# Block attention: normalised exponentials, and turns of the value products that accumulate

## What was changed

The exponentials are multiplied by the reciprocal of their sum before the value products are made. The products of both units of a block go to one store, each pair `(s, t)` with its 128 columns side by side in the order query head, key group, element. For each row `s`, TensorE turns the `s + 1` pieces of 128 columns into the same PSUM region, accumulating: 36 turns a block. The sums of a unit, their bank, and the evictions of them are gone. The projection's weight rows are loaded in the new order of heads by four transfers. The products of a block wait until the turns of the block before it are done; the residual of a block moves ahead by one unit, and some steps of ScalarE and TensorE change places.

```diff
+        def value_to(par, t):
+            at = 4 * UNIT + (t * S - t * (t - 1) // 2) * D
+            return room(prod, at, (S - t) * QH, G, HD)[:, :, 2 * par:2 * par + 2, :].rearrange("p m l d -> p l m d")
+
+        def values_from(s, t):
+            at = 4 * UNIT + (t * S - t * (t - 1) // 2 + s - t) * D
+            return prod[:, at:at + D]
...
+                if n == "wproj":
+                    for q in range(QH):
+                        sp.dma_start(C[n][q * G * HD:(q + 1) * G * HD, :], src.rearrange("(g q d) o -> q g d o", g=G, q=QH)[q]).then_inc(W["consts_in"], 16)
...
             def values_of_unit(u):
                 h, par = u // 2, u % 2
                 dve.wait_ge(W["s_exp"], u + 1)
-                wait_past(dve, "unit_kept", u - 1)
                 V.tensor_reduce(ssum[par], sc2[par], AX_X, ALU.add).then_inc(W["s_sum"], 1)
+                dve.wait_ge(W["s_sum"], u + 1)
+                V.reciprocal(srcp[par], ssum[par]).then_inc(W["s_rsum"], 1)
+                dve.wait_ge(W["s_rsum"], u + 1)
+                V.tensor_tensor(sc2[par], sc2[par], srcp[par].unsqueeze(3).broadcast_to([P, 2, S * QH, S]), ALU.mult).then_inc(W["s_norm"], 1)
                 if u in POOL_UNITS:
-                    dve.wait_ge(W["s_sum"], u + 1)
-                    V.reciprocal(ssum[par], ssum[par]).then_inc(W["s_rsum"], 1)
                     return
-                wait_past(dve, "pv_ready", u - 1)
+                dve.wait_ge(W["s_norm"], u + 1)
+                if h:
+                    dve.wait_ge(W["turned"], turn_of("b", h - 1, 1)[0])
                 dve.wait_ge(W["v_placed"], h + 1)
...
-            def keep_unit(u):
...
             for u in range(2 * TT):
                 if u + 1 < 2 * TT:
                     scores_of_unit(u + 1)
-                if u >= 4 and u % 2 == 0:
-                    residual(u // 2 - 2)
+                if u >= 3 and u % 2:
+                    residual(u // 2 - 1)
                 values_of_unit(u)
-                if u:
-                    keep_unit(u - 1)
...
-            def value_sums(u):
...
             def turn_block(h):
-                pe.wait_ge(W["unit_kept"], 2 * h + 2)
+                units_made(pe, 2 * h + 2)
                 for g in range(2):
-                    turn("b", h, g, block_out[:, h % 2])
+                    k, dst = turn_of("b", h, g)
+                    wait_past(pe, "turn_kept", k - 2)
+                    for s in range(g * TT, (g + 1) * TT):
+                        for t in range(s + 1):
+                            i = M.matmul(dst[:, s % TT * P:(s % TT + 1) * P], values_from(s, t), C["identf"][:], is_transpose=True, start=(t == 0), stop=(t == s))
+                    i.then_inc(W["turned"], 1)
...
-                pool.wait_ge(W["s_exp"], u + 1)
-                pool.wait_ge(W["pv_ready"], u - 1)
+                pool.wait_ge(W["s_norm"], u + 1)
+                pool.wait_ge(W["turned"], turn_of("b", h - 1, 1)[0])
```

More of the change, by code:

```diff
@@ L40 @@
 PIECES = [("qkv", h, j) for h in range(TT) for j in reversed(range(S // 2))]
-PIECE_BANK, VALUE_BANK, SUM_BANK = 2, 3, 4
+PIECE_BANK, VALUE_BANK, PIECE_BANK_2, UNIT_BANK = 2, 3, 6, 4
 PROJ_GROUPS = [(5, 0, 3), (6, 3, 6), (7, 6, 8)]
@@ L161, in build @@
         bT = room(flat, 4096, S * P)
-        block_out = room(flat, 5120, 2, S, D)
         less0, only0 = room(flat, 7168, P), room(flat, 7296, P)
@@ L194, in build, with from_key @@
         UNIT = S * (S + 1) // 2 * QH * HD
-        def from_key(kind, par, t):
+        def from_key(par, t):
             at = (t * S - t * (t - 1) // 2) * QH * HD
-            return room(prod, (2 * kind + par) * 2 * UNIT, 2, UNIT)[:, :, at:at + (S - t) * QH * HD]
+            return room(prod, par * 2 * UNIT, 2, UNIT)[:, :, at:at + (S - t) * QH * HD]
+        def value_to(par, t):
[4 more added lines that the diff above has]
+            return prod[:, at:at + D]
         grid = 2 * S * S * QH
@@ L227, in build @@
         bank = [banks[:, i * T:(i + 1) * T] for i in range(8)]
-        smax = bank[VALUE_BANK][:, S * G * HD:S * G * HD + 2 * S * QH].rearrange("p (l m) -> p l m", l=2)
+        smax = bank[UNIT_BANK][:, 0:2 * S * QH].rearrange("p (l m) -> p l m", l=2)
+        srcp = [bank[UNIT_BANK][:, (1 + i) * 2 * S * QH:(2 + i) * 2 * S * QH].rearrange("p (l m) -> p l m", l=2) for i in range(2)]
         names = """first_in consts_in filled folds_made scaled_made wz_ready wz_kept lat_ready lat_kept wx_ready wx_kept
@@ L233, in build @@
             moments spread_done dev_done off_done zb_done zb_part xn_done turned turn_kept piece_ready piece_kept ratio_done
-            qk_prod qk_score s_max s_diff s_exp s_sum s_rsum v_placed pv_prod pool_pv pv_ready unit_kept
+            qk_prod qk_score s_max s_diff s_exp s_sum s_rsum s_norm v_placed pv_prod pool_pv
             proj_ready h1_done proj_read spread2_done dev2_done off2_done z2_done row_of_logits
@@ L250, in wait_past @@
                 eng.wait_ge(W[name] if isinstance(name, str) else name, count)
-        n_first, n_consts = 16 * len(first), 16 * len(later)
+        n_first, n_consts = 16 * len(first), 16 * (len(later) + QH - 1)
         chunks = [(i, min(T, CAP - i)) for i in range(0, CAP, T)]
@@ L271, in piece_bank @@
         def piece_bank(k):
-            return (PIECE_BANK, SUM_BANK)[k % 2] if k < S else PIECE_BANK
+            return (PIECE_BANK, PIECE_BANK_2)[k % 2] if k < S else PIECE_BANK
         def bank_free(k):
@@ L320, in _ @@
             for n, src in later.items():
-                sp.dma_start(C[n][:], src).then_inc(W["consts_in"], 16)
+                if n == "wproj":
+                    for q in range(QH):
+                        sp.dma_start(C[n][q * G * HD:(q + 1) * G * HD, :], src.rearrange("(g q d) o -> q g d o", g=G, q=QH)[q]).then_inc(W["consts_in"], 16)
+                else:
+                    sp.dma_start(C[n][:], src).then_inc(W["consts_in"], 16)
             sp.wait_ge(W["empty_made"], 1)
@@ L470, in scores_of_unit @@
                     dve.wait_ge(W["qk_prod"], S * u + S - t)
-                    i = V.tensor_reduce(sc[:, :, t * QH:, t], from_key(0, par, t).rearrange("p l (m d) -> p l m d", d=HD), AX_X, ALU.add)
+                    i = V.tensor_reduce(sc[:, :, t * QH:, t], from_key(par, t).rearrange("p l (m d) -> p l m d", d=HD), AX_X, ALU.add)
                 i.then_inc(W["qk_score"], 1)
                 dve.wait_ge(W["qk_score"], u + 1)
-                dve.wait_ge(W["v_placed"], max(1, (u + 1) // 2))
                 V.tensor_reduce(smax, sc, AX_X, ALU.max).then_inc(W["s_max"], 1)
@@ L492, in values_of_unit @@
                 for t in range(S):
-                    i = V.tensor_tensor(from_key(1, par, t).rearrange("p l (m d) -> p l m d", d=HD),
+                    i = V.tensor_tensor(value_to(par, t),
                                         sc2[par][:, :, t * QH:, t].unsqueeze(3).broadcast_to([P, 2, (S - t) * QH, HD]),
@@ L576, in _ @@
                     scores_of_unit(u + 1)
-                if u >= 4 and u % 2 == 0:
-                    residual(u // 2 - 2)
+                if u >= 3 and u % 2:
+                    residual(u // 2 - 1)
                 values_of_unit(u)
-                if u:
-                    keep_unit(u - 1)
             dve.wait_ge(W["consts_in"], n_consts)
             V.tensor_scalar(ebase1[:], C["ebase"][:], 1.0, None, ALU.add)
-            residual(TT - 2)
             spreads(0, TT - 1, "mean2", "dev2", "spread2_done")
@@ L587, in _ @@
             centred(0, TT - 1)
-            keep_unit(2 * TT - 1)
             choices(0, TT - 1, 1)
@@ L807, in _ @@
             M.transpose(bank[5][:, D:2 * D], C["wproj"][:], C["identf"][:]).then_inc(W["lat_ready"], 1)
+            pe.wait_ge(W["piece_kept"], S)
             M.matmul(bank[6][:, 0:D], less0, C["wq"][:], start=True, stop=False)
@@ L888, in project_v @@
                     pe.wait_ge(W["ao_done"], earlier[-1] + 1)
-                elif V_BANK[s] == SUM_BANK:
-                    pe.wait_ge(W["unit_kept"], 2 * TT)
-                    pe.wait_ge(W["piece_kept"], len(PIECES))
+                elif V_BANK[s] == UNIT_BANK:
+                    pe.wait_ge(W["s_norm"], 2 * TT)
                 else:
@@ L895, in project_v @@
                 project_heads(s, bank[V_BANK[s]], 3).then_inc(W["v_ready"], 1)
-            value_sums(0)
             project_rows(2, (1, 0))
-            value_sums(1)
             turn_normed(0)
@@ L902, in _ @@
             turn_block(0)
-            value_sums(2)
+            project_rows(3, (3, 2))
             project_block(0)
-            project_rows(3, (3, 2))
-            value_sums(3)
             project_rows(3, (1, 0))
@@ L909, in _ @@
             turn_block(1)
-            value_sums(4)
+            turn_normed(2)
             project_block(1)
-            turn_normed(2)
-            value_sums(5)
             turn_normed(3)
             turn_block(2)
-            value_sums(6)
             project_block(2)
-            value_sums(7)
             turn_block(3)
```

(17 more changed lines are left out.)

## The computation

```python
scores = jnp.einsum('bgqsd,bgtd->bgqst', qb, kb) * scale
scores = jnp.where(causal, scores, jnp.finfo(scores.dtype).min)
attn = jax.nn.softmax(scores, axis=-1)
ao = jnp.einsum('bgqst,bgtd->bgqsd', attn, vb)
ao = jnp.transpose(ao.reshape(B, NH, S, HD), (2, 0, 1, 3)).reshape(S, B, H)
proj = jnp.einsum('sbh,oh->sbo', ao, proj_weight)
h1 = hidden_states + proj
```

## Baseline

| what | before |
| --- | --- |
| median of 3 runs | 404.99 us |
| time of the profiled execution: span | 403.0 us |
| DVE busy | 367.4 us (91%) |
| PE busy | 300.0 us (74%) |
| POOL busy | 248.8 us (62%) |
| ACT busy | 175.8 us (44%) |
| DVE on the chain that ended last | 67% |
| PE on that chain | 13% |

### Profiler output for the unedited kernel

The page is one execution under the profiler, slowest core; times in us unless marked ns, Lnnn a source line. Parts: engine busy times, 40 slices in busy tenths (PEclk is TensorE's granted clock), DMA queues, the critical chain, the costliest instruction groups (busy, mean ns, idle before and its releaser), DMA issues.

```text
span 403.0 us, 5161 instructions
## 1 busy us (share of the span) xinstructions
PE 300.0 (74%) x1734; PEld 237.3 (59%) x1734; DVE 367.4 (91%) x499; ACT 175.8 (44%) x388; POOL 248.8 (62%) x268
## 2 busy tenths in 40 slices
PE   0846989495974473636267999999999999999890
PEld 0744567374663372236156679687779669668740
DVE  4999899979697999999999999999899999996666
ACT  2657383734172721110011667557672756561050
POOL 2397881892000577777773785587797777775271
PEclk9959899797896856959569899999999989999996
DMA  7599980000000111111113943213331321111936
GB/s 198 139 213 199 279 254 2 2 0 1 2 0 0 33 54 48 53 53 55 53 53 103 297 109 115 68 54 100 93 101 46 114 72 54 39 54 48 339 104 182
DMA packets 53719, 38.09 MB, mean 95 GB/s; under 512 B 5497, under 2 KB 50366, under 8 KB 53694
## 3 DMA queue, kind: packets, MB, share of 16 engines
q1 hardware_dynamic: 49086, 28.25, 28.0%
q0 software_dynamic: 4608, 9.51, 7.0%
HBM read 16.55 MB, written 21.20 MB: 94 GB/s over the span
## 4 chain that ended last, share of the span: by engine, by line
DVE 67%; PE 13%; issue 11%; ACT 5%; POOL 2%; DMA 2%; DVEq 0%; POOLq 0%; ACTq 0%
DVE prod L305 13%; DVE prod L297 12%; DVE score L651 12%; PE banks L831 4%; DVE stat L404 3%; DVE score L471 3%; POOL expert_rows L1420 2%; DVE score L638 2%; DVE hsum L675 2%; PE banks L992 2%; DVE hmax L669 2%; DVE prod L493 2%; PE banks L769 1%; DVE xn_all L526 1%; DVE flat L508 1%
## 5 line engine op out<-in xcount | busy, mean ns | idle before, releaser
L1392 POOL DMA_INDIRECT slot_rows<-rows_all,scatter_at x64 | 62.9, 982 | 60.5 <-DVE scatter_at L625 41.3
L1420 POOL DMA_INDIRECT expert_rows<-flat,to_at x80 | 79.8, 998 | 24.8 <-issue 20.9
L305 DVE TENSOR_TENSOR prod<-score,banks 128x2048 f32<-128x2048 f32 x32 | 70.9, 2268 | 3.5 <-PE banks L992 3.5
L992 PE MATMUL banks<-c_identf,prod 128*128 128x128 f32 x512 | 61.0, 282 | 13.2 <-DVE prod L305 13.2
L992 PEld LDWEIGHTS banks<-c_identf,prod 128*128 128x128 f32 x512 | 59.4, 147 | 14.3 <-DVE prod L305 14.3
L1355 POOL TENSOR_TENSOR prod<-rows_all,block_kv 128x64 f32<-128x64 f32 (+3 forms) x64 | 48.6, 794 | 16.1 <-ACT block_kv L1123 16.0
L297 DVE TENSOR_TENSOR prod<-banks,qkv_h 128x2048 f32<-128x2048 f32 x24 | 53.8, 2283 | 0.5
L651 DVE TENSOR_REDUCE score<-prod 128x512 f32<-128x4096 f32 x12 | 53.0, 4420 | 0.4
L962 PE MATMUL banks<-flat 128*128 128x512 f32 (+1 forms) x96 | 38.9, 550 | 4.4 <-ACT flat L1269 2.2
L856 PE MATMUL banks<-wx,qkv_h 128*128 128x128 f32 x192 | 31.8, 330 | 9.2 <-ACT qkv_h L1142 7.7
L831 PE MATMUL banks<-prod,c_identf 128*128 128x448 f32 (+7 forms) x128 | 37.8, 452 | 0.0
(11 more groups left out here) (196 smaller groups left out, 496.1 us busy)
## 6 DMA issues: line engine op xcount, KB each, us to landing
slot_rows<-prod SPq DMA_DIRECT2D x20, 264.0 KB, 7.9
flat<-slot_rows SPq DMA_DIRECT2D x16, 264.0 KB, 3.4
expert_rows<-prod SPq DMA_DIRECT2D x8, 512.0 KB, 6.0
flat<-expert_rows SPq DMA_DIRECT2D x8, 512.0 KB, 9.0
xn_all<-in_x SPq DMA_DIRECT2D x4, 512.0 KB, 4.8
flat<-in_w SPq DMA_DIRECT2D x16, 128.0 KB, 2.2
out<-rows_all SPq DMA_DIRECT2D x7, 256.0 KB, 3.2
expert_rows<-flat,to_at POOLq DMA_INDIRECT x80, 2.2
```

Of the source, the lines that this page charges most:

```text
L305: return eng.tensor_tensor(value_pair(a // 2)[:, a % 2, :].rearrange("p (g h d) -> p g h d", g=H, h=H), p.rearrange("p h g -> p g h").unsq ...
L992: i = M.matmul(head_bank(s, p)[:, a * P:(a + 1) * P], value_pair(p)[:, a % 2, g * D:(g + 1) * D], C["identf"][:], is_transpose=True, start ...
L1392: Q.indirect_dma_start(slots_d, bass.IndirectOffsetOnAxis(ap=scatter_at[:, k, n:n + 1], axis=0), z2x[:, h, s, part], None, element_offset= ...
L1420: Q.indirect_dma_start(expert_d, bass.IndirectOffsetOnAxis(ap=to_at[:, e % 3, a:a + 1], axis=0), ye[:, e % 2, a, :], None).then_inc(ye_out ...
```

## Expected

VectorE was taken to bound the stretch; removed work and waits save at most 8 us, but new waits move the last residual from 118.25 to near 121 us, so the end moves by 3 us: 408 us, range 400 to 414.

## Measured

Slower: a run takes 2.7% more time than it did.

The changed kernel takes 415.02 us (median of 4 runs, 414.59 to 415.28), against 404.11 us for the kernel before in the same comparison: ratio 1.0274, 95% interval 1.0236 to 1.0311. It is slower. Ratios here leave disturbed runs out and medians do not, and the kernel before varies from run to run (402.58 to 410.75 us over all comparisons), so a ratio can differ from the quotient of two medians by up to 0.9%.

The account below looks back on a forecast made before the run.

Parts of the forecast that it names:

- Busy time: VectorE, value stage: 6.5 us of evictions removed against 5.5 us of normalising products; saves 1 us, with waits at most 8.
- Length of the turns: TensorE, each block's 36 accumulating turns: some 4 us at the slow rate, the rest fast, 6.6 us estimated.
- The fear that they all run at the slow rate: TensorE's turns: 9 us for 36, 2.4 us more for each of four blocks, about 418 us; slower by over 2%: 0.13.
- The reason for the cost: Both units of a block share one store, so the next block's products wait for 36 turns of the last.
- The first waits: VectorE, ahead of the next block's products: the first wait for turns should cost about 2.6 us.
- The chain through GpSimd: From unit 5's products through block 2's turns and residual to the last residual: starts near 121 us, was 118.25.
- The routing choices: VectorE, ahead of the last residual: some 7.5 us of work that fits into the last gap.
- What follows: After the last residual: the end moves by 3 us and everything behind it follows on VectorE.

## Review

### Why the prediction was wrong

Each of the four blocks of tokens (0 to 3) is made as two units (0 to 7), and a block's residual is the step of VectorE that adds the block's projection.

The main cause of the slower time is that the change moves the residual of each block ahead by one unit in VectorE's list, where it has to wait for a projection that is not there yet and holds up the products and normalised exponentials that TensorE and GpSimd wait for. The changed kernel took 415.02 us against 404.11. With only the residuals put back it took 406.93 us, 8.1 less; and the kernel before with that move alone took 416.60 us, a ratio of 1.0319 (1.0265 to 1.0373) where the whole change has 1.0274. The second cause is that the turns of the first two blocks stand behind other turns in TensorE's list: with these moved ahead as well the kernel took 400.46 us, a ratio of 0.9935 (0.9907 to 0.9963). The second cost, 6.5 us there, is larger than the 2.8 us that were left, so this kernel is faster than the one before.

The prediction was 408 us, range 400 to 414, with 79% on a time within 2%. The direction of the estimate was right, its size, 3 us, was not, and the range missed by 1 us.

- Busy time. It said that sixteen evictions of value sums, 404 ns each, go and eight normalising products of some 688 ns come. They took 687 ns each; right. The 6.9 us of waiting for the value sums went too; right, and it did not decide anything, as 15.0 us of other waits took its place.
- Length of the turns. It estimated 6.6 us for the 36 accumulating turns of a block. They took 5.02, 4.13, 6.03 and 6.86 us. Right within what matters. The fear that they all run at the slow rate, 9 us a block, did not come true.
- The reason for the cost. It blamed the one store of products, which makes a block wait for the turns of the block before. This step failed as the main cause: with a second store the kernel still took 414.17 us, because VectorE's waits moved from the products to the residuals (4.53, 3.10 and 3.39 us). The prediction had the residual's new place in its walk, but not as the cause and with no price of its own; it never asked what the time would be with that line left where it was.
- The first waits. For VectorE it put 2.6 us ahead of block 1's products and named none ahead of block 2's; they were 5.17 and 2.56 us. This term was mis-sized by 5.1 us. The turns were to start about when their products were there. In fact block 0's products ended at 48.26 us and the turns began at 54.55, because the turns of another block stand before them in TensorE's list and waited for ScalarE, which in turn had waited for VectorE's products. With the turns moved ahead alone the wait of 5.17 us was gone and the kernel took 410.24 us, 4.8 less. With the residuals put back alone the wait of 2.56 us was gone.
- The chain through GpSimd. GpSimd makes the value products of units 5 and 6. The prediction had unit 5's products end near 97 us, the turns of block 2 near 104, unit 7's products near 113 and the last residual start near 121. Measured: 103.6, 109.7, 119.0 and 126.97. The order of the chain was right. The walk was 6.6 us early at its first station, of which the two waits just named make up 5.1 us by their size, and the later ones carry about 6 us of it. The routing choices, said to take 7.5 us and to fit into the last gap, took 7.9 (119.02 to 126.92) and filled it. That is most of the 7 us between the 408 forecast and the 415 measured. GpSimd stood idle for 10.49 us there, waiting for VectorE to normalise unit 5, work that VectorE reached only behind the scores of unit 6 and block 1's residual. Normalising earlier alone brought the kernel to 410.74 us.
- What follows. It let the time behind the last residual stay as it was. That time grew by 1.5 us, since ScalarE's 16 activations slid in front of the last block's square root (VectorE waited 1.33 us for it).

TensorE's granted clock is lower in the changed kernel, 0.841 as its mean against 0.882, and one might blame it. It does cost something: the 36 turns of block 3 began at a granted clock of 0.50 and took 6.86 us, where block 1's, at 1.00 from 81 us on, took 4.13. But it does not decide between the kernels: with the residuals back the mean was 0.841 too, at 406.93 us, the fastest kernel of all had 0.846, and the slowest, with the residuals' move alone, 0.868.

### What to carry to other kernels

Where engines work through lists of their own, the place of a step in the list has a price apart from what the step costs: ask of each step moved ahead whether its input is there when the engine reaches it, and who is waiting for what now stands behind it. Price every moved line on its own, even one that looks like a mere adjustment to the real change; here the moved line alone cost 11.5 us in the kernel before (spans of 414.5 and 403.0 us), and the real change with its lists in a good order ran 0.65% under the kernel before (whether that kernel would gain as much from a like order was not tried). And when a wait for a buffer is taken away, look at what the engine waits for next; if it is the same producer, little is won: 0.9 us here.

### What the hardware showed that was not expected

TensorE's clock rose in a stretch of turns alone. The windows of the kernel after, core 0 (stretch, its length, busy time and count of PE, PEld, DVE, ACT, POOL, then the granted clock as a share of 2.4 GHz):

```profile
117.00:119.00 2.00, 0.00 (x0) 0.00 (x0) 2.00 (x8) 0.00 (x0) 0.00 (x0) 0.50 0.00 0
...
123.00:124.00 1.00, 1.00 (x6) 1.00 (x5) 0.90 (x4) 0.00 (x0) 0.00 (x0) 0.50 0.00 0
124.00:125.00 1.00, 1.00 (x8) 1.00 (x7) 0.93 (x4) 0.00 (x0) 0.00 (x0) 0.66 0.00 0
125.00:126.00 1.00, 1.00 (x11) 1.00 (x10) 0.93 (x3) 0.02 (x1) 0.00 (x0) 1.00 0.00 0
```

TensorE was idle at 117 to 119 us, at 1.2 GHz, and the stretches left out are at 0.50 too; from 119.08 to 125.78 it ran only block 3's accumulating turns, and from 125 us on these ran at 2.4 GHz. (A count takes in what reaches over the edges of its stretch, so it is no rate.) The turns of block 2, from 103.69 us on, show the same: 0.50 up to 107 us, 1.00 from 108. The Trainium skill says of transposes, under "TensorE: Matmul & The Clock Gate", Part 4, that the full clock does not engage for them, as they do not count as busy in the same way; the durations it gives are for bf16. For these turns of 4-byte data the measurement says otherwise, and it decides. By the page all 36 would have stayed slow, which I estimate at 8.9 us from the 1.97 us that eight other turns took at 0.50 (88.17 us); block 3's took 6.86.

A short VectorE product with both operands in SBUF takes longer while GpSimd works. It is the residual's first product, 128x64, in the kernel before and then in the kernel after:

```profile
90.31 2.60 DVE L523 TENSOR_TENSOR flat<-block_kv,mom 128x64 f32<-128x64 f32 x1
...
91.75 0.22 DVE L524 TENSOR_TENSOR flat<-block_kv,mom 128x64 f32<-128x64 f32 x1
```

It took 2.60 us while GpSimd's value products ran from 81.69 to 92.83 us, and 0.22 us with GpSimd idle (87.53 to 98.02 us). The eight traces of this case hold it 32 times: ten times it took 0.34 to 2.60 us, each while GpSimd made products, and 22 times 0.21 or 0.22 us, with GpSimd idle (once GpSimd began 0.16 us after it). The Trainium skill says, under "SBUF — State Buffer", "Who interferes with whom", that a VectorE instruction with two SBUF inputs contends with a GpSimd one that reads SBUF; the traces agree.
